# Attention 1 opens with a tile of keys in place of a value tile, and four value tiles, key tiles and weight quarters move behind and between its first score units

## The chip, the cores and the metric

The kernel runs on the 8 cores of one Trainium2 chip. Cores 0 to 3 are one die, cores 4 to 7 the other. Each core holds one batch and one quarter of its output rows, and computes everything that its own rows need; the cores exchange nothing and do not wait for each other. The time is the device time of the slowest core in microseconds (us). Engines are named as in the profile: PE (TensorE, matmuls), ACT (ScalarE), DVE (VectorE), POOL (GpSimd), SP (SyncE, which here only issues DMAs).

## What is computed

Four layers of attention and feed-forward follow each other on `x` (2 x 256 x 512), with a context `ctx` (2 x 512 x 512). The change lies at the seam of the second and the third of these steps:

```
x = x + L0_ffn(layernorm(x))          # silu(x Wg) * (x Wu), then Wd
x = x + L1_xattn(layernorm(x), ctx)   # attention 1

# L1_xattn: 32 heads of 128, 4 key/value heads
h = concat([ctx, latents])            # 512 + 256 rows
q = latents @ Wq ; k = h @ Wk ; v = h @ Wv
out = softmax(q k^T / sqrt(128)) @ v
return out @ Wo
```

## The kernel before

Every product with weights is done in three matmuls on a high and a low half of each operand (`mm3`, lines 701 to 703). ACT writes the high half (a rounded copy), and DVE or POOL writes the low half (source minus high). So a tile that PE makes in PSUM goes to ACT (`_hi`), then to DVE (`_lo`), and only then are tile and PSUM bank free. A weight block of 128 x 2048 is loaded by a DMA into `raw_A`, `raw_B` or `raw_C` (step `W`), copied by ACT (`HI`), and its low half is made by POOL (62.5% of the columns) and DVE (the rest) (`LO`). It may be done whole, or in halves or quarters.

The order of all this is one list of steps, written out by hand in functions such as `ffn_steps` and `attention1_steps`. Every engine walks the same list and issues its own part of each step, so an engine's order is the list's order. The steps that matter here are:

- `("GU", i)`, `("D", i)`: the gate/up and the down product of the feed-forward, i = 0 to 10. `D` of 10 waits for `inner` of `GU` 10, whose last piece (`inner_lo`) POOL makes. After it come `Yadd`, `bn` and `xn` on DVE (with `rstd` on POOL): the sum into `X` and the layer norm. `xnT` are the eight transposes of the result, after which the latents' part of `H` is there.
- `("V", m, 0)`: a value tile, rows 128 m to 128 m + 127 of context (m = 0 to 3) or latents (m = 4, 5); 12 matmuls of 512 columns, from `w_B` (`w_v2`).
- `("K", g, 0)`, `("K", g, 1)`: the keys of head g over the context (12 matmuls of 512 columns) and over the latents (12 of 256 columns), from `w_C` (`w_k2`).
- `("q", j, half)`: queries of two heads, 24 matmuls of 256 columns, from `w_A` (`w_q2`).
- For each of 64 units u: `S` (scores, 3 matmuls of 512 and 3 of 256 columns; DVE takes the row maximum and writes `nbias`), `X` (ACT: exponential), `R` (DVE: `rinv`; POOL: `prob` times `rinv`), `T` (PE: six transposes of `prob`; ACT `PT_hi`, DVE `PT_lo`). Four units later `PV` multiplies with the values, and `Wo` with the output weights.

In the loop over units PE runs `S` of u + 2, then `T` of u, then whatever filler the list puts in that turn (`q`, `K`, `PV`, `Wo`); at the end of the turn may stand a piece of a weight block and then `R` of u + 2. So POOL's `prob` of unit u + 2 is queued behind POOL's part of the weight piece of that turn.

A `HI` waits until every product issued ahead of it in the list is done, since it overwrites the weights which these read (line 1087 and the waits ahead of it). PE alternates between two PSUM banks for all tiles (`bank_g`), so a tile waits for the `_lo` of the tile two before it. `S` waits for the last keys of its head and its queries to be in SBUF.

Of the kernel before, what the change touches and what calls it, by code (L numbers as in the profile page):

```python
# [30 lines left out]
B, SQ, D = 2, 256, 512  # L31
# [3 lines left out]
KT = D // P  # L35
TT = SQ // P
CT = SC // P
KV = SC + SQ
KVT = KV // P
# [6 lines left out]
IT = -(-INTER // P)  # L46
# [82 lines left out]
def split(load, n=1):  # L129
    return [(k, load, i, n) for i in range(n) for k in ("HI", "LO")]  # L130


def loaded(slot, array, row):
    load = (slot, array, row)
    return [("W", load), *split(load)]
# [84 lines left out]
def followed(block, jobs):  # L220

    out = []
    for tt in range(tiles_of(block)):
        out += [*jobs[tt], ("bn", block, tt)]
    return out + [("xn", block, tt) for tt in range(tiles_of(block))]


def turned(block):
    return [("xnT", tt) for tt in range(tiles_of(block))]
# [8 lines left out]
def ffn_steps():  # L238
    def gu(i):
        return [*loaded("AB"[i % 2], "w_gu", i)] if i < IT else []  # L240

    def dn(i):
        return [*loaded(f"dn{i % 2}", "w_dn", i)] if i < IT else []

    out = [("begin",), *turned(1), *split(("dn0", "w_dn", 0)), *split(("B", "w_gu", 1)), ("context",), ("GU", 0), *gu(2), *dn(1), ("W", ("C", "w_k2", 0))]

    beside = [*[[("lows", kt)] for kt in range(KT)], *[split(("C", "w_k2", 0), 4)[2 * i:2 * i + 2] for i in range(4)], [("gate_split",)]]
    for i in range(IT - 1):
        out += [("GU", i + 1), *gu(i + 3)]
        out += beside.pop(0) if beside else []  # L250

        if i + 1 == IT - 2:
            out += [*loaded("B", "w_v2", 0)]
        if i + 1 == IT - 1:
            out += [*loaded("A", "w_q2", 0)]
        out += [("D", i), *dn(i + 2)]
    return out + [("V", 0, 0), ("D", IT - 1), *followed(2, [[("Yadd", tt)] for tt in range(TT)])]


def attention1_steps():  # L260


    units = 8 * GROUPS
    per_kv = units // KV_HEADS[2]

    def brought(load, n):

        parts = split(load, n)
        return [[("W", load), *parts[0:2]], *[parts[i:i + 2] for i in range(2, 2 * n, 2)]]

    out = [("begin",), ("V", 1, 0), ("V", 2, 0), *turned(2), ("V", 3, 0), ("K", 0, 0), *[("V", m, 0) for m in range(CT, KVT)],
           *loaded("B", "w_o2", 0), ("K", 0, 1), ("q", 0, 0), ("q", 0, 1),
           ("S", 0), ("S", 1), ("X", 0), ("R", 0), ("X", 1), ("R", 1), ("K", 1, 0)]
    pieces = brought(("A", "w_q2", 1), 2)
    for u in range(units - 2):
        j, r = divmod(u, 8)
        more = j + 1 < GROUPS
        out += [("S", u + 2), ("T", u), ("X", u + 2)]
        if r == 0 and j:
            out += [("PV", 2 * j - 1)]  # L280
        if r == 1 and j:
            out += [("Wo", 2)]
        if r == 2 and j:
            out += [("Wo", 3)]
        if r == 3 and more:
            out += [("q", j + 1, 0)]
        if u % per_kv in (per_kv - 6, per_kv - 4) and per_kv < u < units - per_kv:
            out += [("K", u // per_kv + 1, (u % per_kv - per_kv + 6) // 2)]
        if u == 0:
            out += [("K", 1, 1)]  # L290
        if r == 5:
            out += [("PV", 2 * j)]
        if r == 6:
            out += [*([("q", j + 1, 1)] if more else []), ("Wo", 0)]
        if r == 7:
            out += [("Wo", 1)]

        if r == 2 and j:
            pieces = brought(("B", "w_o2", j), 4)
        if r == 6 and j + 2 < GROUPS:  # L300
            pieces = brought(("A", "w_q2", j + 2), 4)
        if r == 6 and j + 2 == GROUPS:
            pieces = brought(("A", "w_ex", 0), 4)
        out += [*(pieces.pop(0) if pieces else []), ("R", u + 2)]

    return out + [("W", ("B", "w_ex", 1)), ("W", ("A", "w_ex", 2)), ("T", units - 2), ("Wo", 0), ("T", units - 1), ("Wo", 1), ("PV", 2 * GROUPS - 1),
                  *followed(3, [[("Wo", 2)], [("Wo", 3)]])]
# [103 lines left out]
def build_program(nc, ins, out, blocks=8):  # L411
    ctx = ExitStack()
    with ctx:  # L413
        sems = {}

        def sem(name):
            if name not in sems:
                sems[name] = ctx.enter_context(nc.semaphore(name))
            return sems[name]
# [8 lines left out]
        X = sb(ctx, "X", [P, TT, D])  # L428
# [138 lines left out]
        S = [flat[:, 1024 * i:1024 * i + KV] for i in range(2)]  # L567
# [128 lines left out]
        def _(pe):  # L696
            c = Counts()
# [37 lines left out]
            def do(step, block):  # L735
                k = step[0]
                if k in ("xnT", "xqT", "xT"):
                    tt = 0 if k == "xT" else step[1]
# [4 lines left out]
                    for kt in range(KT):  # L743
                        m = nc.tensor.transpose(t[:, kt * P:kt * P + P], xn[:, tt, kt * P:kt * P + P], ident[:, :])  # L744
# [13 lines left out]
                elif k == "qmm":  # L758
                    tt = step[1]
# [44 lines left out]
                elif k == "K":  # L804
                    _, g_, n = step
                    w_ = weights("C")
                    lo, hi = SPAN[n]
                    if n == 1 and g_ == 0:
                        pe.wait_ge(sem("t_done"), c.at("t_done"))
                    g = bank_g()  # L810
                    keys_done[g_] = c.at("g_done", 1)
                    for kt in range(KT):
# [845 lines left out]
```

## Time and profile before

| | |
|---|---|
| median of three runs | 760.73 us (758.77 to 760.78) |
| the profiled execution | 765.96 us |
| its span on the slowest core (5) | 764.1 us |
| spans of all cores | 751.3 to 764.1 us |
| PE busy | 675.1 us, 88% of the span |
| DVE, ACT, POOL busy | 62%, 45%, 35% |
| HBM traffic | 103 GB/s over the span |
| DMA of a 1 MB weight block, issue to landing | 6.1 us |

The span runs from the first to the last instruction of a core; the device time of the same execution is 1.9 us more. Start times below are us from a core's own first instruction. The granted clock of PE has two levels here, 2.4 and 1.2 GHz, so a mean of 0.81 over a stretch means that a part of it was run at 1.2 GHz. A bracket at the end of a timeline row is the idle time of that engine ahead of the instruction, and who ended it.

### The profile page before, as it was taken

To read this page: it belongs to the slowest core of one execution; us is meant where nothing else is said; L and a number is where in the kernel's file an instruction comes from. 1 tells how busy PE (TensorE), PEld (TensorE's weight loads), DVE (VectorE), ACT (ScalarE), POOL (GpSimd) and SP (SyncE) were. 2 spreads that over 40 slices of the span, in tenths; PEclk is the share of its full clock that TensorE was granted. 3 is DMA by queue.
4 is the path that set the end of the run, shared out by engine and by line. 5 is a ranking of instruction groups with operands and counts; after the bars stand their busy time and mean duration, and the time that the engine had idled before them with its cause. 6 is when DMAs were issued, how large, how long until landed. Compare 5 with 4: busy or idle time off the path is not lost. (4 is left out here: it accounts for less than half of the span.)

```text
span 764.1 us, 10222 instructions; the slowest of 8 cores (751.3 to 764.1 us)
## 1 busy us (share of the span) xinstructions
PE 675.1 (88%) x3771; PEld 567.2 (74%) x3771; DVE 473.6 (62%) x881; ACT 346.1 (45%) x744; POOL 263.8 (35%) x240
## 2 busy tenths in 40 slices
PE   4698898999999999999976999899999995589984
PEld 1587687888888888888865778678887884479552
DVE  6567636577767687777764686235553589546412
ACT  3355436466656565656642335336563463211000
POOL 2397614244433343334432482023231243120000
PEclk9799998999999999999998999989999999668875
DMA  7355400211111111111121541044333555369100
GB/s 216 129 175 183 165 1 13 99 57 56 55 56 56 56 56 56 56 56 56 56 67 56 197 175 57 10 171 151 111 111 111 167 192 192 148 195 327 63 1 7
DMA packets 15121, 79.49 MB, mean 104 GB/s; under 512 B 2272, under 2 KB 2400, under 8 KB 7904
## 3 DMA queue, kind: packets, MB, share of 16 engines
q1 hardware_dynamic: 15072, 78.84, 30.2%
q8 instruction: 31, 0.51, 0.3%
q14 instruction: 18, 0.15, 0.1%
HBM read 78.70 MB, written 0.13 MB: 103 GB/s over the span
## 5 line engine op out<-in xcount | busy, mean ns | idle before, releaser
L1512 POOL TENSOR_TENSOR w_B_lo<-raw_B,w_B_hi 128x320 fp32r<-128x320 f32 (+5 forms) x59 | 86.5, 1475 | 96.8 <-ACT w_B_hi L1087 96.8
L1562 POOL TENSOR_SCALAR prob<-prob,rinv 128x768 f32<-128x768 f32 x80 | 72.8, 912 | 113.0 <-DVE rinv L1360 113.0
L1512 POOL TENSOR_TENSOR w_A_lo<-raw_A,w_A_hi 128x320 fp32r<-128x320 f32 (+4 forms) x47 | 64.6, 1379 | 107.3 <-ACT w_A_hi L1087 107.3
L894 PE MATMUL banks<-ident,prob 128*128 128x128 f32 x480 | 69.0, 280 | 22.5 <-DVE PT_lo L1216 17.2
L1169 ACT ACTIVATE PT_hi<-banks 128x384 fp32r<-128x384 f32 x160 | 69.8, 489 | 30.0 <-PE banks L894 29.6
L1216 DVE TENSOR_TENSOR PT_lo<-banks,PT_hi 128x384 fp32r<-128x384 f32 x160 | 81.2, 548 | 1.9 <-ACT PT_hi L1169 1.7
L1162 ACT ACTIVATE prob<-banks,nbias 128x768 f32<-128x768 f32 x64 | 57.9, 906 | 46.7 <-DVE nbias L1355 46.7
L1350 DVE TENSOR_REDUCE top<-banks 128x1 f32<-128x768 f32 x80 | 75.5, 943 | 1.1 <-PE banks L703 1.0
L894 PEld LDWEIGHTS banks<-ident,prob 128*128 128x128 f32 x480 | 54.2, 142 | 28.6 <-issue 12.9
L1329 DVE TENSOR_TENSOR w_B_lo<-raw_B,w_B_hi 128x192 fp32r<-128x192 f32 (+4 forms) x57 | 51.7, 913 | 16.2 <-ACT w_B_hi L1087 15.4
L701 PE MATMUL banks<-KX_hi,QX_hi 128*128 128x512 f32 (+1 forms) x160 | 55.8, 349 | 0.0
L1087 ACT ACTIVATE w_B_hi<-raw_B 128x1024 fp32r<-128x1024 f32 (+2 forms) x59 | 50.6, 879 | 10.7 <-DMA raw_B<-in_w_xk 8.0
L701 PE MATMUL banks<-H_hi,w_A_hi 128*128 128x256 f32 x176 | 52.6, 299 | 3.0 <-issue 1.5
L703 PE MATMUL banks<-KX_hi,QX_lo 128*128 128x512 f32 (+1 forms) x160 | 54.3, 339 | 0.0
L702 PE MATMUL banks<-KX_lo,QX_hi 128*128 128x512 f32 (+1 forms) x160 | 54.2, 339 | 0.0
L701 PE MATMUL banks<-PT_hi,VX_hi 128*128 128x512 f32 (+1 forms) x144 | 53.0, 368 | 0.0
L703 PE MATMUL banks<-PT_hi,VX_lo 128*128 128x512 f32 (+1 forms) x144 | 51.1, 355 | 0.0
L702 PE MATMUL banks<-PT_lo,VX_hi 128*128 128x512 f32 (+1 forms) x144 | 51.0, 354 | 0.0
L702 PE MATMUL banks<-H_lo,w_A_hi 128*128 128x256 f32 x176 | 50.5, 287 | 0.0
L703 PE MATMUL banks<-H_hi,w_A_lo 128*128 128x256 f32 x176 | 50.5, 287 | 0.0
L1540 POOL TENSOR_TENSOR rstd<-var,neg_half 128x1 f32<-128x1 f32 x13 | 8.5, 658 | 101.8 <-DVE var L1247 101.8
L1087 ACT ACTIVATE w_A_hi<-raw_A 128x512 fp32r<-128x512 f32 (+2 forms) x47 | 37.8, 815 | 11.9 <-PE banks L703 5.6
(246 smaller groups left out, 1670.8 us busy)
## 6 DMA issues: line engine op xcount, KB each, us to landing
raw_B<-in_w_o SPq DMA_DIRECT2D x15, 1024.0 KB, 6.1
raw_A<-in_w_q SPq DMA_DIRECT2D x12, 1024.0 KB, 6.1
scale<-in_scale_w SPq DMA_DIRECT2D x6, 1024.0 KB, 9.0
raw_A<-in_w_ex SPq DMA_DIRECT2D x4, 1024.0 KB, 5.9
raw_B<-in_w_ex SPq DMA_DIRECT2D x4, 1024.0 KB, 6.0
raw_A<-in_w_gu SPq DMA_DIRECT2D x6, 512.0 KB, 3.2
raw_C<-in_w_k SPq DMA_DIRECT2D x3, 1024.0 KB, 6.9
raw_Q<-in_w_q SPq DMA_DIRECT2D x3, 1024.0 KB, 9.2
```

What stands on the lines that cost most here:

```text
L701: nc.tensor.matmul(o, a[0], b[0], start=start, stop=False)
L702: nc.tensor.matmul(o, a[0], b[1], start=False, stop=False)
L703: return nc.tensor.matmul(o, a[1], b[0], start=False, stop=stop)
L894: m = nc.tensor.transpose(t[:, m_ * P:m_ * P + P], probs(block, u)[:, kk:kk + P], ident[:, :])
L1087: copy(w[slot][0][:, at:end], raw[slot][:, at:end], ACT.Copy).then_inc(sem("hi_" + slot), 1)
L1162: copy(probs(block, u)[:, :], S[u % 2], ACT.Exp, bias=nbias[:, u % 4:u % 4 + 1], scale=scale, accum_out=rsum[:, u % 4:u % 4 + 1]).then_inc ...
L1169: copy(turned_probs(block, u, 0, half), src, ACT.Copy).then_inc(sem("hi"), 1)
L1216: tt_(dst, src, f32(hi_), ALU.subtract).then_inc(sem(done), 1)
L1329: tt_(w[slot][1][:, at:end], raw[slot][:, at:end], f32(w[slot][0][:, at:end]), ALU.subtract)\
L1350: nc.vector.reduce_max(top[:, u % 4:u % 4 + 1], S[u % 2], AX.X).then_inc(sem("s_max"), 1)
L1512: return nc.gpsimd.tensor_tensor(dst, src, f32(hi_), ALU.subtract)
L1562: nc.gpsimd.tensor_scalar(p[:, :], p[:, :], rinv[:, u % 4:u % 4 + 1], 1.0, ALU.mult, ALU.mult)\
```

## The change

The keys of head 0 over the context take the place of the first value tile in front of the last down product. Ahead of the first scores now stand that tile, the four value tiles of the context, the latents' keys of head 0 and the first half of the queries. Value tile 4 and the second half of the queries move behind `S` of 0 and 1, value tile 5 into turn u = 0, and the keys of head 1 into turns 1 and 4. The output weights (`w_o2`, slot B) are no longer split whole ahead of the scores, but in quarters in the turns u = 2 to 5, behind the two halves of the query weights (u = 0 and 1). Their DMA is issued from the same place in SP's queue. The wait for the context's low halves moves from the first value tile to the first keys.

```diff
-    return out + [("V", 0, 0), ("D", IT - 1), *followed(2, [[("Yadd", tt)] for tt in range(TT)])]
+    return out + [("K", 0, 0), ("D", IT - 1), *followed(2, [[("Yadd", tt)] for tt in range(TT)])]
...
-    out = [("begin",), ("V", 1, 0), ("V", 2, 0), *turned(2), ("V", 3, 0), ("K", 0, 0), *[("V", m, 0) for m in range(CT, KVT)],
-           *loaded("B", "w_o2", 0), ("K", 0, 1), ("q", 0, 0), ("q", 0, 1),
-           ("S", 0), ("S", 1), ("X", 0), ("R", 0), ("X", 1), ("R", 1), ("K", 1, 0)]
-    pieces = brought(("A", "w_q2", 1), 2)
+    out = [("begin",), ("V", 0, 0), ("V", 1, 0), *turned(2), ("V", 2, 0), ("K", 0, 1), ("q", 0, 0), ("V", 3, 0), ("W", ("B", "w_o2", 0)),
+           ("S", 0), ("S", 1), ("X", 0), ("R", 0), ("X", 1), ("R", 1), ("V", CT, 0), ("q", 0, 1)]
+    out_parts = split(("B", "w_o2", 0), 4)
+    pieces = [*brought(("A", "w_q2", 1), 2), *[out_parts[i:i + 2] for i in range(0, 8, 2)]]
+    beside = {0: [("V", CT + 1, 0)], 1: [("K", 1, 0)], 4: [("K", 1, 1)]}
...
-        if u == 0:
-            out += [("K", 1, 1)]
+        out += beside.get(u, [])
...
-                    if n == 1 and g_ == 0:
-                        pe.wait_ge(sem("t_done"), c.at("t_done"))
+                    if g_ == 0:
+                        pe.wait_ge(sem("ctx_lo"), KT) if n == 0 else pe.wait_ge(sem("t_done"), c.at("t_done"))
```

ACT's rows at the end of the feed-forward show the swap of the first tile; `KX` and `VX` are keys and values, and the table load is that of the exponential.

```order
 L1108 ACTIVATE inner_hi<-gated 128x256
 L1087 ACTIVATE w_A_hi<-raw_A 128x2048
-L1115 ACTIVATE VX_hi<-banks 128x512
+L1120 ACTIVATE KX_hi<-banks 128x512
 L1073 ACT_TABLE_LOAD
```

Nothing else moves there: the tile's copy still stands behind the copy of the query weights.

POOL's rows from the layer norm's `rstd` to turn u = 6, before:

```order
L1540 TENSOR_TENSOR rstd<-var,neg_half 128x1 x2
L1512 TENSOR_TENSOR w_B_lo<-raw_B,w_B_hi 128x1280
L1562 TENSOR_SCALAR prob<-prob,rinv 128x768 x2
L1512 TENSOR_TENSOR w_A_lo<-raw_A,w_A_hi 128x640
L1562 TENSOR_SCALAR prob<-prob,rinv 128x768
L1512 TENSOR_TENSOR w_A_lo<-raw_A,w_A_hi 128x640
L1562 TENSOR_SCALAR prob<-prob,rinv 128x768 x5
```

The same stretch of POOL after the change:

```order
L1540 TENSOR_TENSOR rstd<-var,neg_half 128x1 x2
L1562 TENSOR_SCALAR prob<-prob,rinv 128x768 x2
L1512 TENSOR_TENSOR w_A_lo<-raw_A,w_A_hi 128x640
L1562 TENSOR_SCALAR prob<-prob,rinv 128x768
L1512 TENSOR_TENSOR w_A_lo<-raw_A,w_A_hi 128x640
L1562 TENSOR_SCALAR prob<-prob,rinv 128x768
L1512 TENSOR_TENSOR w_B_lo<-raw_B,w_B_hi 128x320
L1562 TENSOR_SCALAR prob<-prob,rinv 128x768
L1512 TENSOR_TENSOR w_B_lo<-raw_B,w_B_hi 128x320
L1562 TENSOR_SCALAR prob<-prob,rinv 128x768
```

The piece of 1280 columns is gone from ahead of the first `prob`; quarters of 320 columns (two more follow) now stand between later ones, and the two halves of `w_A` stay ahead of the `prob` of units 2 and 3.

DVE's rows of turns u = 1 and u = 2 after the change:

```order
L1216 TENSOR_TENSOR PT_lo<-banks,PT_hi 128x3x128 x2
L1216 TENSOR_TENSOR KX_lo<-banks,KX_hi 128x512
L1329 TENSOR_TENSOR w_A_lo<-raw_A,w_A_hi 128x384
L1360 RECIPROCAL rinv<-rsum 128x1
L1350 TENSOR_REDUCE top<-banks 128x1
L1355 TENSOR_SCALAR nbias<-top 128x1
L1216 TENSOR_TENSOR PT_lo<-banks,PT_hi 128x3x128 x2
L1329 TENSOR_TENSOR w_B_lo<-raw_B,w_B_hi 128x192
L1360 RECIPROCAL rinv<-rsum 128x1
```

Before, neither `KX_lo` nor `w_B_lo` stood in these two turns: the keys of head 1 came ahead of turn 0 and in it.

## Rows read from the trace of the kernel before

**Rows 1.** The page: busy us of each engine, share of the span, instructions
```profile
PE 675.1 (88%) x3771; PEld 567.2 (74%) x3771; DVE 473.6 (62%) x881; ACT 346.1 (45%) x744; POOL 263.8 (35%) x240
```

**Rows 2.** PE by stretches, core 5: length, busy, granted clock, DMA share, GB/s
```profile
78.00:98.00 20.00, 16.75 (x76) 0.91 0.42 152
124.00:142.00 18.00, 14.43 (x84) 0.81 0.35 117
```

**Rows 3.** The same stretches, core 0
```profile
78.00:98.00 20.00, 16.75 (x74) 0.83 0.45 157
124.00:142.00 18.00, 13.86 (x98) 1.00 0.31 117
```

**Rows 4.** The first of these stretches, core 4
```profile
78.00:98.00 20.00, 16.77 (x83) 1.00 0.47 157
```

**Rows 5.** Timeline of PE, core 5, 84 to 96 us: start, length
```profile
84.32 0.76 PE L701 MATMUL banks<-w_B_hi,H_hi 128*128 128x512 f32 x1 [3.00 <-POOL w_B_lo L1512]
...
88.78 0.39 PE L701 MATMUL banks<-w_dn_hi,inner_hi 128*128 128x512 f32 x1
...
90.15 0.39 PE L701 MATMUL banks<-w_B_hi,H_hi 128*128 128x512 f32 x1
...
95.60 1.04 PE L744 MATMUL banks<-ident,xn 128*128 128x128 f32 x8
```

**Rows 6.** Timeline of DVE, core 5, around the last down product
```profile
87.50 0.96 DVE L1329 TENSOR_TENSOR w_A_lo<-raw_A,w_A_hi 128x768 fp32r<-128x768 f32 x1 [2.29 <-ACT w_A_hi L1087]
...
90.22 0.74 DVE L1307 SCALAR_TENSOR_TENSOR X<-banks,small,X 128x512 f32<-128x512 f32 x1
...
91.95 0.15 DVE L1247 TENSOR_SCALAR var<-mean_var 128x1 f32<-128x1 f32 x1
...
94.80 0.55 DVE L1258 TENSOR_SCALAR xn<-X,mean_var,rstd 128x512 f32<-128x512 f32 x1 [0.45 <-POOL rstd L1540]
```

**Rows 7.** Timeline of PE, core 1, the same place
```profile
82.66 0.50 PE L701 MATMUL banks<-w_B_hi,H_hi 128*128 128x512 f32 x1 [3.00 <-POOL w_B_lo L1512]
```

**Rows 8.** Timeline of DVE, core 1, the same place
```profile
87.33 0.74 DVE L1307 SCALAR_TENSOR_TENSOR X<-banks,small,X 128x512 f32<-128x512 f32 x1
```

**Rows 9.** Timeline of POOL, core 5
```profile
85.74 0.74 POOL L1512 TENSOR_TENSOR inner_lo<-gated,inner_hi 128x256 fp32r<-128x256 f32 x1 [1.47 <-ACT inner_hi L1108]
87.54 3.74 POOL L1512 TENSOR_TENSOR w_A_lo<-raw_A,w_A_hi 128x1280 fp32r<-128x1280 f32 x1 [1.07 <-ACT w_A_hi L1087]
...
128.52 1.91 POOL L1512 TENSOR_TENSOR w_A_lo<-raw_A,w_A_hi 128x640 fp32r<-128x640 f32 x1 [0.90 <-ACT w_A_hi L1087]
130.42 0.90 POOL L1562 TENSOR_SCALAR prob<-prob,rinv 128x768 f32<-128x768 f32 x1
```

**Rows 10.** Timeline of PE, core 5, the first units
```profile
122.69 0.39 PE L701 MATMUL banks<-KX_hi,QX_hi 128*128 128x512 f32 x1
...
124.32 0.47 PE L701 MATMUL banks<-KX_hi,QX_hi 128*128 128x512 f32 x1
...
127.68 0.88 PE L894 MATMUL banks<-ident,prob 128*128 128x128 f32 x6 [2.06 <-POOL prob L1562]
...
131.37 1.54 PE L894 MATMUL banks<-ident,prob 128*128 128x128 f32 x6 [1.18 <-POOL prob L1562]
...
136.80 0.39 PE L701 MATMUL banks<-KX_hi,QX_hi 128*128 128x512 f32 x1
...
174.65 0.92 PE L894 MATMUL banks<-ident,prob 128*128 128x128 f32 x6 [1.29 <-DVE PT_lo L1216]
```

**Rows 11.** Timeline of ACT, core 5: a key tile's copy, a weight half's
```profile
120.13 0.59 ACT L1120 ACTIVATE KX_hi<-banks 128x512 fp32r<-128x512 f32 x1
...
127.39 1.05 ACT L1087 ACTIVATE w_A_hi<-raw_A 128x1024 fp32r<-128x1024 f32 x1
```

**Rows 12.** Timeline of DVE, core 5: two quarters of a weight block
```profile
161.07 1.05 DVE L1329 TENSOR_TENSOR w_A_lo<-raw_A,w_A_hi 128x192 fp32r<-128x192 f32 x1
...
164.82 0.36 DVE L1329 TENSOR_TENSOR w_A_lo<-raw_A,w_A_hi 128x192 fp32r<-128x192 f32 x1
```

## The prediction

> **What bounds the kernel now.** I read the page first: PE is busy for 88% of the span, no other engine above 62% [rows 1]. So time can be won only where PE stands still or runs at the lower clock, and I went to the timeline of PE around the steps that the change touches. There are two such places.
>
> The first is the seam to attention 1. The first value tile begins at 84.32 us after 3.00 us of idleness, ended by POOL's low half of `w_B` [rows 5]. Behind such a hole the clock may fall: between 78 and 98 us the granted mean is 0.91 on core 5, 0.83 on core 0 and 1.00 on core 4 [rows 2 to 4]. At 1.2 GHz half the work is lost, so a mean of 0.91 over 20 us costs 20 x 0.09 = 1.8 us, and 0.83 costs 3.4. The same hole thus costs 0, 1.8 or 3.4 us more, by the core.
>
> The second is in the first units. `T` of 2 waits 2.06 us and `T` of 3 1.18 us for POOL's `prob`, and between 124 and 142 us the clock is 0.81 on core 5: 18 x 0.19 = 3.4 us [rows 2, 10]. About 0.6 of that lies in the second hole, where nothing ran anyway, which leaves 2.8. Core 0 kept its clock there [rows 3]. So core 5 loses 3.24 + 2.8 = 6.0 us at this place. What makes `prob` late is POOL's own order: the second half of `w_A_lo` runs from 128.52 for 1.91 us, `prob` of unit 3 behind it from 130.42 for 0.90, and `T` of 3 starts at 131.37 [rows 9, 10].
>
> **The change, part by part.** PE's work is the same: as many tiles, units and matmuls. Only the order moves, so the sum is one of waits.
>
> *The seam.* The keys need `w_C` and the context's low halves, both there since the feed-forward's middle, so the tile can start where the idleness began, at 84.32 - 3.00 = 81.3. Twelve matmuls of 512 columns at (90.15 - 88.78) / 6 = 0.228 us [rows 5] take 2.7 us, to 84.1. Then comes the last `D`, and now it waits: `inner_lo` ends on POOL at 85.74 + 0.74 = 86.5 [rows 9]. So the hole of 3.0 turns into one of 2.4 in front of `D`, which starts 2.3 us earlier than 88.78 and ends at 87.9, if the clock holds.
>
> Who waits for that is DVE's sum into `X` and the layer norm behind it, the chain to `xnT`. On core 5 the sum starts at 90.22 and `xnT` at 95.60, 5.4 us later [rows 5, 6]. The sum can't start 2.3 us earlier, since in front of it on DVE stand `w_A_lo`, which ends at 87.50 + 0.96 = 88.5, and the new tile's low half. How early it can be is shown by core 1, whose first tile ran at full clock: the sum started 87.33 - 82.66 = 4.7 us after that tile [rows 7, 8], against 90.22 - 84.32 = 5.9 on core 5. So the floor is 84.3 + 4.7 = 89.0: the gain is 1.2 us on a core like 5, and nothing on one like 1 or 4. `rstd` on POOL doesn't spoil it: it has to wait for `w_A_lo`, which ends at 87.54 + 3.74 = 91.3 [rows 9], and the variance, which is there 91.95 + 0.15 - 90.22 = 1.9 us behind the sum's start [rows 6], comes at about 90.9. `xnT` then starts at 94.4. The cover of PE, value tiles 0 and 1, is 24 x 0.228 = 5.5 us and ends at 93.4 at full clock. If the clock falls in the hole of 2.4, `D` and part of the tiles take up to twice as long and PE comes at 95.0 to 96: gain between 0.6 and -0.4. I put the seam at **0.8 us gained**, bounds -1.0 (a core that kept its clock and now loses it) and 2.0 (one like core 0, which gets 3.4 back down to the floor of DVE).
>
> *Ahead of the scores.* `K` over the latents is short, so the queries behind it wait some 0.2 us for a bank, as they do now; nothing changes. The cut of `w_B` is gone from ahead of `prob` 0, but POOL had nothing to do there, so it wins nothing by itself. Between `S` of 1 and `T` of 0 PE now has a value tile, half the queries and `S` of 2, some 6.5 us, in place of keys and `S` of 2, 3.8. Those 3.8 were already just enough. No gain.
>
> *`T` of 2.* `prob` of 2 stands on POOL behind the first half of `w_A_lo`, whose copy on ACT waits for the end of value tile 5. From there: tile's copy 0.59, `w_A_hi` 1.05, `w_A_lo` 1.91, `prob` 0.90 [rows 9, 11], with hand-overs 4.6 us. PE meanwhile has `S`, `T` (a unit is 124.32 - 122.69 = 1.63 [rows 10]), the keys of head 1 (2.7) and `S` (about 1.05): 5.4 us. The wait of 2.06 is gone, with 0.8 to spare. If the keys did not cover it, it would be back at 1.9.
>
> *`T` of 3.* The same chain of 4.6 us now hangs on the end of those keys, as their tile stands ahead of the second half of `w_A`. PE has until then `S` of 4, `T` of 2 and `S` of 5: 1.63 + 1.05 = 2.7. So here is a **new hole of 1.9 us**, where there were 1.18.
>
> *The quarters of `w_B`*, turns 2 to 5. POOL gets four pieces of 320 columns for the one of 1280, DVE four of 192, ACT four of 512. A turn's chain on DVE (maximum, `PT_lo`, quarter, `rinv`) grows from some 2.2 to 2.6 us, against 1.63 of PE, but turns 3 to 5 hold queries, keys and `PV`, over 8 us of filler. The price of a quarter on DVE is 0.36 us, or 1.05 where POOL's piece started just ahead of it [rows 12]; the latter I expect in turns 3 and 5, behind `QX_lo` and `OX_lo`. The wait that this leaves is at `T` of 5, about 0.3 us; bounds 0 and 2.1 (0.7 in each of three turns). The Trainium skill ("SBUF — State Buffer", Who interferes with whom) says that a VectorE instruction with two SBUF inputs and a GpSimd one that reads SBUF exclude each other, and that the second to issue waits for the whole of the first. By that rule all four quarters could pay the 0.7, 2.8 us on DVE, where the rows make it two of four; the sum would be worse by up to that 2.1.
>
> *DMAs.* The first `w_o2` block is issued where it was. The next one waits on SP for the last quarter's low half, now in turn 5; its first copy is in turn 10, five turns of at least 1.6 us with filler in most, against 6.1 us for such a load. Hidden; without that cover it would be a microsecond or two once.
>
> *Clock behind the new hole.* Core 5's clock fell around holes of 2.06 and 1.18 together, core 0's did not, and behind the 1.29 at 174.65 the six transposes took 0.92 against 1.54 at the low clock, so it held [rows 3, 10]. A single hole of 1.9 lies between. One fall costs 1.8 (the smallest step seen); I take 0.8, bounds 0 and 1.8.
>
> *Sum.* Units: 6.0 lost now, less 1.9 + 0.3 + 0.8 = 3.0, makes 3.0 gained. With the seam's 0.8: **3.8 us**. The profiled execution took 765.96 us (span 764.1), so it would take 762.2; it lies 0.7% above the median of the runs, and taken in proportion 760.73 becomes **757.0 us**. All later stages are driven by semaphores of the same list, so what is won here should stay won.
>
> **The rivals.**
> - *The clock falls in both new holes on the slowest core.* There are eight cores and the slowest counts. The seam then gives about 0, the units 6.0 - 1.9 - 0.3 - 1.8 = 2.0: 758.7. For it: 3.00 idle took the clock of cores 0 and 5. Against: both new holes are shorter, and the old ones are already in the 760.73.
> - *The hole at `T` of 3 barely costs and the clock holds.* 2.0 from the seam, 6.0 - 1.2 from the units: 6 to 7 us, 754.2. It needs the chain to be 0.7 shorter than the rows make it.
> - *The quarters crowd `T` of 4 to 6*, each 0.7: 757.0 + 2.1 = 759.1. For it the 1.05 [rows 12]; against it the filler of turns 3 to 5.
> - *Slower.* PE drops to 1.2 GHz in the hole before `D` and stays there until `xnT`. `D` and two value tiles are 30 x 0.228 = 6.8 us, doubled 13.7: `xnT` at 100.2, 4.6 later. With the least gain of the units, 2.0, that is +2.6: 763.3. It decides from 2.0 us lost, that is if more than 4.3 of the 6.8 us of work run at the low clock. Against it: after a longer hole core 5 lost only 1.8 and core 4 nothing.
>
> **How the numbers follow.** The forecast gets 0.51, the first rival 0.20, the second 0.15, the third 0.09, the fourth 0.05. About 0.3%, 2.3 us, is what a measurement of this kernel can tell from no change; that is a time under 758.4. The forecast and the second rival are faster, of the first rival 4 in 20 and of the third 3 in 9: 0.73 faster. The rest of these two, 0.22, is the same, 0.05 slower. The range reaches from 753.6, near the best case, to 759.7, where the seam's -1.0 meets the units' 2.0.
>
> **What the next profile would show.** Right: PE's first tile is keys near 81.3 with no wait on `w_B_lo`; a wait of about 2.4 for `inner_lo` before the last `D`; the sum into `X` near 89.0 and `xnT` between 94.4 and 95.2; no wait at `T` of 2; one of about 1.9 for `prob` at `T` of 3; at most some tenths at `T` of 4 to 6. Wrong would make it: waits of over 0.5 us at three or more of these `T`, a clock below 0.9 in the first 20 us behind the seam on most cores, or a change in the stretches after 200 us, for which I have no cause.

## The result and the profile after

The changed kernel took 754.24 to 757.32 us in its undisturbed executions. Against the kernel before on the same chip the ratio is **0.9941 [0.9918, 0.9964]**, which makes 756.2 us of 760.73; a second set on another chip, with only two executions of the changed kernel behind it, gave 0.9926 [0.9893, 0.9958]. The forecast was 757.0. In some executions certain cores stand at a granted clock of 0.81 for a long stretch, mostly some 160 us from 131 to 137 us on; such executions are left out of the ratio here, and of such a core only what lies ahead of that stretch is compared.

The page after: its head, and busy us of each engine.

```profile
span 753.7 us, 10234 instructions; the slowest of 8 cores (749.8 to 753.7 us)
...
PE 663.0 (88%) x3771; PEld 558.4 (74%) x3771; DVE 474.1 (63%) x884; ACT 345.9 (46%) x747; POOL 264.2 (35%) x243
```

The profiled execution took 755.55 us, 10.4 less than that of before. That is more than the ratio says, because the one shown for before was itself late: its die of cores 4 to 7 spent 616 to 619 us behind the first units, where its other die and the changed kernel spend 609 to 614. Far from the change, between 600 and 740 us, core 5 had a clock of 0.83 then:

```profile
600.00:740.00 140.00, 115.70 (x627) 0.83 0.53 175
```

and has 0.88 now, where core 0 also stands:

```profile
600.00:740.00 140.00, 108.53 (x608) 0.88 0.49 160
```

So the totals of two profiles can't price this change. I use distances between landmarks that every core has: from the start of the last down product but one, to DVE's sum into `X`, to ACT's first copy of the layer norm's transposes (**the seam**), and from that copy to its first copy of `OX` (**the units**). The far ends are rows of ACT, core 5, before:

```profile
96.29 1.09 ACT L1102 ACTIVATE H_hi<-banks 128x512 fp32r<-128x512 f32 x2
...
145.10 0.60 ACT L1174 ACTIVATE OX_hi<-banks 128x512 fp32r<-128x512 f32 x1 [2.37 <-PE banks L703]
```

The same two rows after:

```profile
96.41 1.08 ACT L1102 ACTIVATE H_hi<-banks 128x512 fp32r<-128x512 f32 x2
...
140.62 0.60 ACT L1174 ACTIVATE OX_hi<-banks 128x512 fp32r<-128x512 f32 x1 [1.33 <-PE banks L703]
```

The down product stood at 79.70 before and stands at 80.24 after, so on core 5 the seam went from 16.59 to 16.17 us and the units from 48.81 to 44.21.

| us, eight cores | before | after |
|---|---|---|
| to the sum into `X` | 9.28 to 11.39 | 9.32 to 9.35 |
| the seam | 14.99 to 17.70 | 15.89 to 16.20 |
| the units | 46.81 to 49.05 | 44.18 to 44.40 |
| seam and units | 63.9 to 65.6 | 60.2 to 60.6 |

The last row falls by 3.4 to 5.0 us by core, 4.3 in the mean, against 4.5 by the ratio. In the mean of the eight cores the seam gives 0.1 of this and the units 4.2. PE on core 5 after; the bracket is the hole:

```profile
83.80 0.39 PE L701 MATMUL banks<-H_hi,w_C_hi 128*128 128x512 f32 x1
...
87.22 0.77 PE L701 MATMUL banks<-w_dn_hi,inner_hi 128*128 128x512 f32 x1 [2.57 <-POOL inner_lo L1512]
...
95.72 1.03 PE L744 MATMUL banks<-ident,xn 128*128 128x128 f32 x8
...
124.26 0.81 PE L894 MATMUL banks<-ident,prob 128*128 128x128 f32 x6
...
127.88 0.87 PE L894 MATMUL banks<-ident,prob 128*128 128x128 f32 x6 [1.75 <-POOL prob L1562]
...
141.45 0.82 PE L894 MATMUL banks<-ident,prob 128*128 128x128 f32 x6
...
170.19 0.92 PE L894 MATMUL banks<-ident,prob 128*128 128x128 f32 x6 [1.29 <-DVE PT_lo L1216]
```

Against [rows 5, 10]: the 3.00 ahead of the first tile became 2.57 ahead of the last down product; 2.06 and 1.18 at `T` of 2 and 3 became nothing and 1.75. The six transposes behind the 1.75 take 0.87 us, not 1.54: the clock held. PE by stretches, core 5:

```profile
78.00:98.00 20.00, 17.18 (x81) 0.91 0.41 157
110.00:140.00 30.00, 28.25 (x180) 1.00 0.10 36
124.00:142.00 18.00, 16.25 (x112) 1.00 0.17 59
```

All eight cores have 0.91 in the first of these stretches and 1.00 in the other two. Before it was 1.00 on three, 0.91 on three and 0.83 on two in the first; between 110 and 140 us six stood at 0.89. DVE around the last down product, to lay beside [rows 6]:

```profile
88.11 0.96 DVE L1329 TENSOR_TENSOR w_A_lo<-raw_A,w_A_hi 128x768 fp32r<-128x768 f32 x1 [2.28 <-ACT w_A_hi L1087]
88.98 0.68 DVE L1216 TENSOR_TENSOR KX_lo<-banks,KX_hi 128x512 fp32r<-128x512 f32 x1
89.58 0.74 DVE L1307 SCALAR_TENSOR_TENSOR X<-banks,small,X 128x512 f32<-128x512 f32 x1
...
94.15 0.55 DVE L1258 TENSOR_SCALAR xn<-X,mean_var,rstd 128x512 f32<-128x512 f32 x1 [0.44 <-POOL rstd L1540]
```

### The profile page after: what moved, and what is told of

Its sections match the earlier page's. It is cut to its first block and busy times, and to the rows that moved or that the text cites. A ratio compares the mean times of both kernels' runs of the same rounds, so it can differ in the third digit from the quotient of the medians.

```text
span 753.7 us, 10234 instructions; the slowest of 8 cores (749.8 to 753.7 us)
## 1 busy us (share of the span) xinstructions
PE 663.0 (88%) x3771; PEld 558.4 (74%) x3771; DVE 474.1 (63%) x884; ACT 345.9 (46%) x747; POOL 264.2 (35%) x243
## 5 line engine op out<-in xcount | busy, mean ns | idle before, releaser
L1087 ACT ACTIVATE w_B_hi<-raw_B 128x512 fp32r<-128x512 f32 (+2 forms) x62 | 51.1, 845 | 11.6 <-DMA raw_B<-in_w_xk 7.3
```

What stands on the lines that cost most here:

```text
L1087: copy(w[slot][0][:, at:end], raw[slot][:, at:end], ACT.Copy).then_inc(sem("hi_" + slot), 1)
```

## The experiments

The theory: two separate gains, a small one at the seam and a larger one in the units, the latter from the cover that the keys of head 1 give `T` of 2 and from the clock that this keeps. Rivals: one part does all of it; the quarters of `w_B`, not the keys, do it; the seam's gain is eaten by the clock. The expectations call the seam landmark the distance to the layer norm's copy, `H_hi`, and the units landmark that to `OX`.

**The seam alone** (the kernel before, with only the first tile exchanged):

```diff
-    return out + [("V", 0, 0), ("D", IT - 1), ...
+    return out + [("K", 0, 0), ("D", IT - 1), ...
-    out = [("begin",), ("V", 1, 0), ("V", 2, 0), *turned(2), ("V", 3, 0), ("K", 0, 0), ...
+    out = [("begin",), ("V", 1, 0), ("V", 2, 0), *turned(2), ("V", 3, 0), ("V", 0, 0), ...
...
```

> Only the seam of the change: keys (0, 0) ahead of the last D, value tile 0 in their old place, the opening and the units as before. Theory (most of the gain comes from the order around the first units): the sum into X starts 9.3 us after the D ahead of it on every core, the first copy of the transposes 15.9 to 16.2 us after that D (before 15.0 to 17.7), with a wait of 2.57 for inner_lo; the units keep their holes of 2.06 and 1.18 (or 1.76) and the 46.8 to 49 us from that copy to the first copy of OX. Time 0 to 1 us under before, ratio 0.999. Rival (the first tile is what pays, since its 3.00 us are gone): 2.5 to 3 us under before, ratio 0.996.

Measured: sum 9.33 to 9.35, seam 15.96 to 16.21, clock 0.91 on all eight cores, hole 2.55 to 2.58: the seam of the changed kernel. The units stay at 46.7 to 48.8. By the landmarks this edit wins 0.6 us in the mean of the cores (64.1 for seam and units, against 64.7 before). The ratio, 0.9935 [0.9883, 0.9987], says more, some 5 us, and the 0.999 that was expected lies just outside it. The landmarks show nothing of the kind up to the first copy of `OX`; where the rest comes from stays open. So this ratio can't separate the seam's share from the whole gain, and only the landmarks decide here.

**The units alone** (the changed kernel, with the value tile back in front):

```diff
-    return out + [("K", 0, 0), ("D", IT - 1), ...
+    return out + [("V", 0, 0), ("D", IT - 1), ...
-    out = [("begin",), ("V", 0, 0), ("V", 1, 0), *turned(2), ("V", 2, 0), ("K", 0, 1), ...
+    out = [("begin",), ("V", 1, 0), ("V", 2, 0), *turned(2), ("K", 0, 0), ("K", 0, 1), ...
```

> Only the units' side: value tile 0 stays ahead of the last D as before, keys (0, 0) stand behind the transposes, everything from there as changed. Theory: 44.2 us from the first copy of the transposes to the first copy of OX on every core, one hole of 1.76 at T of 3, clock 1.00; the seam as before (15.0 to 17.7 us, hole of 3.00 for w_B_lo). Time 4 us under before, ratio 0.994 to 0.995. Rival (the seam pays): within 1 us of before, ratio 0.999.

This first set gives no ratio, so the kernel was timed again:

> The units' side alone again, for a ratio: theory 0.994 to 0.996, with 44.2 to 44.4 us in the units; no more than 0.3% from the changed kernel. Rival (the seam is half of the gain): 0.997 or more.

Measured in both: units 44.24 to 44.42 on all sixteen cores, one hole of 1.75, clock 1.00 from 110 to 140 us; seam 14.97 to 17.76, hole 3.0, as before. Ratio **0.9942 [0.9922, 0.9961]**, the whole change's own. So the units are the gain that both the landmarks and the ratio show, and the seam adds nothing that this interval can see.

**The cover taken from `T` of 2**: keys of head 1 in turn 3 instead of turn 1.

```diff
-    beside = {0: [("V", CT + 1, 0)], 1: [("K", 1, 0)], 4: [("K", 1, 1)]}
+    beside = {0: [("V", CT + 1, 0)], 3: [("K", 1, 0)], 4: [("K", 1, 1)]}
```

> The changed kernel with the keys (1, 0) in turn 3 and not in turn 1: the same work, but nothing between S and T of turns 1 and 2. Theory: holes of 1.9 at T of 2 and of about 2.2 at T of 3 (4.1 in place of 1.76), and the clock falls in them on most cores, as before the change: 46.6 us from transposes' copy to OX with the clock held, 48.5 without; 2.5 to 4.5 us over the changed kernel, as slow as before. Rival (the later halves and quarters of weights and the shorter opening are what paid, and the place of the keys does not matter): within 0.5 us of the changed kernel, 44.2 to 44.7 us.

PE, core 2 of this kernel, the two holes:

```profile
122.88 0.87 PE L894 MATMUL banks<-ident,prob 128*128 128x128 f32 x6 [1.75 <-POOL prob L1562]
...
126.56 0.88 PE L894 MATMUL banks<-ident,prob 128*128 128x128 f32 x6 [1.74 <-POOL prob L1562]
```

The hole at `T` of 2 is back, at 1.75 where 1.9 was worked out, and the one at `T` of 3 is 1.75 as in the changed kernel, not the 2.2 expected. The units take 46.2 to 46.7 us on cores 0, 1, 6 and 7. So the keys in turn 1 are the cover, worth about 2.0 us.

The expectation that the clock falls in the two holes on most cores failed: between 120 and 130 us, through and behind both holes, it is 1.00 on all eight. The 47.3 to 47.5 us of cores 2 to 5 have another reason. Their clock goes to 0.81 at 132 to 133 us, 5 to 7 us behind the last hole, and stays there until about 295 us, while PE is busy nearly throughout. Core 2 and then core 0 by stretches:

```profile
120.00:130.00 10.00, 6.51 (x49) 1.00 0.22 75
150.00:290.00 140.00, 138.24 (x734) 0.81 0.14 50
```

```profile
120.00:130.00 10.00, 6.74 (x48) 1.00 0.31 107
150.00:290.00 140.00, 136.12 (x836) 1.00 0.17 61
```

So this run does not show that the keys' cover keeps the clock: without it the clock held too, behind holes of 1.75. In the kernel before, and with the seam alone, the hole at `T` of 2 was 2.0 to 2.1 long, and the clock fell behind it on six and on seven cores of eight. For the same stretch at 0.81 this kernel's ratio, 1.0206 [1.0184, 1.0228], is not the price of the edit.

**The second half of `w_A` ahead of the keys of turn 1**, to test what the hole at `T` of 3 hangs on:

```diff
-        out += beside.get(u, [])
+        out += [*(pieces.pop(0) if u == 1 else []), *beside.get(u, [])]
...
-        out += [*(pieces.pop(0) if pieces else []), ("R", u + 2)]
+        out += [*(pieces.pop(0) if pieces and u != 1 else []), ("R", u + 2)]
```

> The changed kernel with the second half of w_A split ahead of the keys (1, 0) in turn 1, so its copy no longer waits for that tile. Theory: POOL's w_A_lo starts as soon as prob of 2 is done, T of 3 waits 0.2 to 0.5 us in place of 1.76, 42.7 to 43.2 us from transposes' copy to OX, 1.3 us under the changed kernel. Rival (the hole is made by POOL's throughput, 0.9 + 1.9 us per unit, not by the tile in front of the copy): the hole stays at 1.3 or more, under 0.5 us gained.

The hole is 0.95 to 0.97, about half of the 1.75, not 0.2 to 0.5. The units take 43.4 to 43.6 us (44.1 on core 3), 0.8 less than in the changed kernel and not the 1.3 expected. The ratio is 0.9951 [0.9914, 0.9989]; two of its six executions, 767.0 and 767.5 us, had two cores at a mean clock of 0.91, and the other four took 758.6 to 759.9 us. ACT of this kernel, core 5, shows what remains:

```profile
121.30 0.90 ACT L1162 ACTIVATE prob<-banks,nbias 128x768 f32<-128x768 f32 x1 [0.98 <-DVE nbias L1355]
122.10 0.19 ACT L1162 ACTIVATION_READ_ACCUMULATOR prob<-banks,nbias 128x1 f32 x1
122.19 1.05 ACT L1087 ACTIVATE w_A_hi<-raw_A 128x1024 fp32r<-128x1024 f32 x1
```

The piece no longer waits for the keys, but for the exponential (`X`) that stands ahead of it on ACT.

**`w_B` split whole ahead of the scores.** In this kernel value tiles 4 and 5 are computed from the output weights, since the split overwrites slot B before they run.

```diff
-... ("V", 3, 0), ("W", ("B", "w_o2", 0)),
+... ("V", 3, 0), *loaded("B", "w_o2", 0),
-    out_parts = split(("B", "w_o2", 0), 4)
-    pieces = [*brought(("A", "w_q2", 1), 2), *[out_parts[i:i + 2] for i in range(0, 8, 2)]]
+    pieces = brought(("A", "w_q2", 1), 2)
```

> The changed kernel with the first block of w_B (output weights) split whole ahead of the scores, as it was, in place of quarters in turns 2 to 5. Theory (the tiles' places pay, the quarters only keep out of the way): hole at T of 3 stays at 1.75, 44.0 to 44.6 us from transposes' copy to OX, within 0.3 us of the changed kernel. Rival (the quarters pay: the whole block holds up POOL and DVE in front of prob of 0): T of 0 or T of 1 waits 1 us or more, 45.5 us or more.

I had overlooked those two tiles. PE, core 5 (this file's line numbers are one lower):

```profile
113.80 0.80 PE L700 MATMUL banks<-w_B_hi,H_hi 128*128 128x512 f32 x1 [4.12 <-POOL w_B_lo L1511]
```

Value tile 4 now waits 4.12 us for the split, the clock falls behind that hole on all eight cores, the units take 49.7 to 51.0 us, and the gain is gone: 0.9997 [0.9965, 1.0029]. The hole at `T` of 3 stays 1.75. With those two tiles behind it the whole split holds up value tile 4, so this run can't say whether the quarters also win something by themselves. It shows that they, or some other split behind these tiles, are what lets value tiles stand behind the first scores at all.

**The cover between `S` of 1 and `T` of 0 taken away**: value tile 4 and the second half of the queries ahead of the scores again.

```diff
-... ("V", 3, 0), ("W", ("B", "w_o2", 0)),
-           ("S", 0), ("S", 1), ("X", 0), ("R", 0), ("X", 1), ("R", 1), ("V", CT, 0), ("q", 0, 1)]
+... ("V", 3, 0), ("W", ("B", "w_o2", 0)), ("V", CT, 0), ("q", 0, 1),
+           ("S", 0), ("S", 1), ("X", 0), ("R", 0), ("X", 1), ("R", 1)]
```

> The changed kernel with value tile 4 and the second half of the first queries ahead of the scores again; turns 0 to 5 as changed. Between S of 1 and T of 0 only S of 2 is left as cover, 1.05 us, where before the change there were 3.8, just enough, and now 6.5. Theory (a wait is hidden by the tiles on PE between a unit's S and its T): T of 0 waits 2.6 to 3.0 us for prob of 0, T of 3 its 1.75 as before; 46.8 to 47.4 us from transposes' copy to OX where the clock holds, up to 2 more where it falls. 2.5 to 4.5 us over the changed kernel. Rival (scores that start earlier pay, the tiles behind them don't): scores start 5.5 us later here, so 5 us over the changed kernel, or no loss at all if their start does not matter; T of 0 waits under 1 us.

PE, core 4:

```profile
116.53 0.47 PE L701 MATMUL banks<-KX_hi,QX_hi 128*128 128x512 f32 x1 [2.53 <-ACT prob L1162]
...
130.29 0.88 PE L894 MATMUL banks<-ident,prob 128*128 128x128 f32 x6 [1.75 <-POOL prob L1562]
```

The wait of 2.53 stands at `S` of 2, not at `T` of 0: that `S` needs the PSUM which the exponential of unit 0 has still to read. The units take 47.1 us on this core, whose clock held, 2.9 more than in the changed kernel and inside the 46.8 to 47.4 expected. So the tiles behind the first scores are cover too, and the rival that only an earlier start of the scores pays is out: it asked for 5 us or for nothing. On cores 1, 2, 3 and 5 the clock fell behind the 2.53, and the units take 48.6 to 49.9. Core 0 (48.1) stood at 0.81 from 136 us on, cores 6 and 7 (53.7 and 52.4) from ahead of the seam; hence this ratio too, 1.0204 [1.0169, 1.0239], is not the price of the edit.

**`w_B` split one product later** at the seam, behind the up product of the last block:

```diff
         if i + 1 == IT - 2:
-            out += [*loaded("B", "w_v2", 0)]
+            out += [("W", ("B", "w_v2", 0))]
         if i + 1 == IT - 1:
-            out += [*loaded("A", "w_q2", 0)]
+            out += [*split(("B", "w_v2", 0)), *loaded("A", "w_q2", 0)]
```

> The changed kernel with the split of w_B (value weights) behind GU 10 in the list in place of behind GU 9; its DMA is issued as before. Theory (the hole before D is made by inner_lo, which is late since DVE's w_dn_lo takes 3.4 us beside POOL's 1280 columns of w_B_lo and POOL is busy with it): w_dn_lo 0.7 to 1.4 us, no wait at D, the sum into X 6.5 to 7.2 us after the D before (9.34), a new wait of 1 to 1.6 for w_B_lo at value tile 0, first transposes' copy 13.0 to 13.6 us after that D (16.2, or 14.6 with the clock held), 2.5 to 3 us gained. Rival (the clock and the layer norm's chain through POOL's w_A_lo set it): under 1 us gained, since rstd still stands behind w_A_lo.

The hole ahead of `D` is gone and one of 1.1 to 1.2 stands ahead of value tile 0, for `w_B_lo`; the clock is 1.00 between 78 and 98 us on all eight cores. The seam takes 13.19 to 13.30 us, as expected, 2.9 less than the changed kernel. But the units then take 45.0 to 45.1 us on the six cores at full clock, 0.8 more than in the changed kernel, so that 2.1 us are won in both and not 2.5 to 3. PE, core 1, shows where the 0.8 stands:

```profile
90.88 0.60 PE L744 MATMUL banks<-ident,xn 128*128 128x128 f32 x4
91.78 0.66 PE L744 MATMUL banks<-ident,xn 128*128 128x128 f32 x4 [0.29 <-DVE xn L1258]
92.47 0.47 PE L701 MATMUL banks<-w_B_hi,H_hi 128*128 128x512 f32 x1
```

PE now comes so early that the second four transposes wait for the second `xn`: the eight take 1.59 us from the first to the value tile behind them, against 0.79 in the changed kernel. The landmark of the seam is the copy of the first four and doesn't see it. The sum comes at 8.22 to 8.33, not the 6.5 to 7.2 expected. DVE, core 1:

```profile
77.89 0.81 DVE L1329 TENSOR_TENSOR w_dn_lo<-raw_dn,w_dn_hi 128x512 fp32r<-128x512 f32 x1 [1.01 <-ACT w_dn_hi L1087]
...
83.39 2.70 DVE L1329 TENSOR_TENSOR w_A_lo<-raw_A,w_A_hi 128x768 fp32r<-128x768 f32 x1 [0.90 <-ACT w_A_hi L1087]
```

POOL, same kernel and core, what ran beside the second:

```profile
81.57 3.70 POOL L1512 TENSOR_TENSOR w_B_lo<-raw_B,w_B_hi 128x1280 fp32r<-128x1280 f32 x1 [1.06 <-ACT w_B_hi L1087]
```

DVE's `w_A_lo` ends 0.8 us behind POOL's piece, which ends at 85.27, as the `w_dn_lo` of the changed kernel ends 0.55 behind it. Neither ends ahead of POOL's, and both end behind it by somewhat less than they take with nothing beside them (0.96 and 0.81). This set gives no ratio.

**Both places mended.** First the later `w_B` with the second half of `w_A` in turn 1 ahead of its exponential:

```diff
-        out += [("S", u + 2), ("T", u), ("X", u + 2)]
+        out += [("S", u + 2), ("T", u), *(pieces.pop(0) if u == 1 else []), ("X", u + 2)]
...
-        out += [*(pieces.pop(0) if pieces else []), ("R", u + 2)]
+        out += [*(pieces.pop(0) if pieces and u != 1 else []), ("R", u + 2)]
```

> Two of these moves: the split of w_B behind GU 10, and the half of w_A in turn 1 ahead of X; the split of w_A (first queries) stays ahead of the last D. Theory: PE's own work from the keys to the transposes is the bound, so w_A in POOL ahead of rstd costs nothing more: 13.0 to 13.6 us, 42.7 to 43.0 us in the units, 4.3 us under the changed kernel. Rival: rstd behind w_A_lo holds the transposes 0.5 us or more over the other kernel.

Measured: 0.9853 [0.9785, 0.992], seam 13.2 (13.7 on core 5), units 43.6 to 43.7, not the 42.7 to 43.0 expected: the second four transposes wait here as with `w_B` later alone. Then the same with the split of `w_A` moved behind value tile 0 (the lines against the changed kernel, without those of turn 1):

```diff
-            out += [*loaded("A", "w_q2", 0)]
+            out += [*split(("B", "w_v2", 0)), ("W", ("A", "w_q2", 0))]
...
-    out = [("begin",), ("V", 0, 0), ("V", 1, 0), ...
+    out = [("begin",), ("V", 0, 0), *split(("A", "w_q2", 0)), ("V", 1, 0), ...
...
```

> Three moves on the changed kernel: the split of w_B behind GU 10, the split of w_A (first queries) behind value tile 0, and the second half of the next w_A in turn 1 ahead of X. Theory: seam as in the kernel with w_B later alone, 12.9 to 13.4 us to the transposes' copy; sum into X at 5.8 to 6.2; T of 3 waits 0.2 to 0.5 in place of 1.76 (0.95 with the half ahead of the keys only), 42.7 to 43.0 us from there to OX. 4.5 us under the changed kernel, ratio to before 0.988. Rival: w_A_lo now ends too late, and the first queries wait 1 us or more for it; gain under 3 us.

Measured: **0.9857 [0.981, 0.9904]**, 751.87 to 753.12 us in all six runs, against 754.24 for the best of the changed kernel, which was timed on another chip. Sum 5.7, seam 13.2, units 42.8 to 42.9 us; seam and units together 56.0 to 56.1, against 60.2 to 60.6 in the changed kernel and 56.8 to 57.3 with `w_A` in its old place. So the last move won 0.8 us, at the second four transposes. The rival of the run before, that these are held up by 0.5 us or more with `w_A` in its old place, thus came true, with DVE's sum into `X` 2.5 us later there (8.2 against 5.7). PE, core 5, all that is left:

```profile
85.52 0.50 PE L701 MATMUL banks<-w_B_hi,H_hi 128*128 128x512 f32 x1 [1.14 <-POOL w_B_lo L1512]
...
121.93 0.92 PE L894 MATMUL banks<-ident,prob 128*128 128x128 f32 x6 [0.32 <-DVE PT_lo L1216]
```

The same core by stretches:

```profile
78.00:98.00 20.00, 18.53 (x97) 1.00 0.35 122
110.00:140.00 30.00, 29.68 (x191) 1.00 0.17 54
```

**The changed kernel again**, on the chip of the units alone:

> The changed kernel again, on this chip beside the others. Ratio to before 0.992 to 0.996; 15.9 to 16.2 us from the D before the hole to the first transposes' copy (14.6 where the clock holds), 44.2 to 44.4 us from there to OX, on every core. If the clock's falls were a matter of the chip or the day, some core would fall in the 1.76 at T of 3.

Measured: 0.9926 [0.9893, 0.9958]. The seam is 16.06 to 16.23 on seven cores and 14.58 on core 4, behind the same hole of 2.57. The units take 44.2 to 44.4 us on three of the eight cores and 44.7 on core 4, which had won 1.6 at the seam and gives 0.5 back while its second four transposes wait. On cores 2, 3, 6 and 7 they take 45.1 to 45.3, so "on every core" failed. Core 2:

```profile
110.00:130.00 20.00, 18.25 (x119) 1.00 0.06 15
135.00:290.00 155.00, 153.23 (x819) 0.81 0.15 54
```

The hole of 1.75 on this core ends at 127.46, and the clock stays at 1.00 until 131.9; then it goes to 0.81 and stays there until about 292. On the other three it does the same from 132 to 134 us. No core went to 1.2 GHz behind the 1.75.

## Why the prediction came out right, and which terms were off

**The seam, 0.8 forecast.** What was worked out from DVE held: the floor of the sum, 89.0 for a down product at 79.70, is 9.3 behind it, and 9.32 to 9.35 is what all cores show; the sum was won by 1.2 on core 5. The hole ahead of `D` is 2.57 for 2.4. The term that was mis-sized is the clock behind it. On core 5 `xn` ended at 94.70, but PE's transposes began only at 95.72, behind a `D` and the first matmuls of value tile 0 that had run at 1.2 GHz. Where the clock held behind this hole (core 4 above, core 3 with the piece ahead of the keys, core 0 with the keys in turn 3) the seam took 14.58 to 14.60 us; where it fell, 16.2. So the fall costs 1.6 at this landmark and 1.1 in seam and units together (59.3 on core 4 above, against 60.4), and in the profile of the changed kernel it came on every core, where I had set something between it and none. Core 5 won 0.4; cores 1, 3 and 4, whose clock had held before, lost 0.9 to 1.1 each, about the bound of -1.0; core 0 won 1.5, inside the bound of 2.0. The seam made the cores alike more than it made them fast.

**`T` of 2, no wait.** So it came on all cores, and with the keys taken away 1.75 was back for 1.9.

**`T` of 3, a hole of 1.9.** 1.75. I built it from instruction lengths plus hand-overs; core 0 of the kernel before, whose clock held, had shown this very chain at the same `T`:

```profile
129.67 0.88 PE L894 MATMUL banks<-ident,prob 128*128 128x128 f32 x6 [2.05 <-POOL prob L1562]
...
133.36 0.87 PE L894 MATMUL banks<-ident,prob 128*128 128x128 f32 x6 [1.76 <-POOL prob L1562]
...
140.05 0.92 PE L894 MATMUL banks<-ident,prob 128*128 128x128 f32 x6 [0.33 <-DVE PT_lo L1216]
```

A core at full clock is the cleaner place to read a chain from.

**The clock behind it, 0.8 reserved.** It held on all eight cores, and on sixteen more with the units alone: the term was 0. The fall to 0.81 on four cores of the second profile comes 4 us or more later and lasts past 290 us, also where PE never waits; I don't count it to this term.

**The quarters, 0.3 at `T` of 5.** No wait came at `T` of 4, 5 or 6. The prices on DVE were as read from [rows 12]: 0.36 in turns 2 and 4, 1.05 in turns 3 and 5, on core 5:

```profile
128.24 0.36 DVE L1329 TENSOR_TENSOR w_B_lo<-raw_B,w_B_hi 128x192 fp32r<-128x192 f32 x1 [0.65 <-ACT w_B_hi L1087]
...
132.77 1.05 DVE L1329 TENSOR_TENSOR w_B_lo<-raw_B,w_B_hi 128x192 fp32r<-128x192 f32 x1
...
136.79 0.36 DVE L1329 TENSOR_TENSOR w_B_lo<-raw_B,w_B_hi 128x192 fp32r<-128x192 f32 x1
...
141.86 1.05 DVE L1329 TENSOR_TENSOR w_B_lo<-raw_B,w_B_hi 128x192 fp32r<-128x192 f32 x1
```

The filler of these turns hid them. A third hole of before, the 0.33 for `PT_lo` in the last row of core 0 above (0.32 on core 5), I had not counted; it is gone as well.

**The sum.** Units on core 5: the 6.0 lost before, plus that 0.32, less 1.75, is 4.6, and 4.60 was measured, where I had 3.0 after reserves of 0.8 and 0.3 that were not needed. The match to 0.03 is luck in part. The holes, 3.24 and 0.32 less 1.75, are 1.8 of it and are measured; the 2.8 for the clock is an estimate. On cores 0 and 6, whose clock had held, the holes account for 2.4 of the 2.8 and 2.6 won, and the other 0.2 to 0.5 I can't assign. If core 5 has that rest too, its fall cost 2.3 to 2.6 us. Nor does the keys' place explain why the clock no longer falls, since it held with them away. That cause stays open; the rows show only that no hole over 1.76 is left there. With the seam core 5 gained 5.0 for a forecast 3.8. The first rival (the clock falls in both new holes) came true at the seam only; the second (6 to 7 us) had 4.8 for the units, right to 0.2, but from a hole of 1.2 at `T` of 3 that was 1.75, and the seam wrong; the third, the quarters, and the slower one did not come. That the forecast of 757.0 lies within 0.8 us of the 756.2 is thus in part luck: an understated gain of the units (3.0 for 4.2 in the mean of the cores) and an overstated one at the seam (0.8 for 0.1) offset each other, and core 5, from which I worked, was at the upper end of what the cores won.

## What to carry to other kernels

Put independent PE work between a score and the transposes that wait for its softmax: one tile of 2.7 us there covered a hole of 1.75 to 2.06. On the cores where the clock had fallen behind the old holes, the whole new order gave some 2.3 to 2.8 us more, by estimate. Put the pieces of a weight block ahead of tiles and exponentials in the list when their slowest engine feeds the next step, since a copy on ACT waits for all that stands before it. Where cores differ by their clock, compare the distances between the same landmarks on all cores, and price a chain on a core whose clock held.

## What the runs showed of the hardware

**The same hole costs differently by core.** Behind the 3.0 us before value tile 0, 24 core profiles (the kernel before and the units alone, twice) show a mean of 1.00, 0.91 or 0.83 between 78 and 98 us, and the seam takes about 15.0, 16.6 or 17.7 us with them. Behind the 2.57 ahead of the last `D` the clock fell on seven or all eight cores in each of six profiles. Behind 2.0 to 2.1 at `T` of 2 it fell on six cores (before) and on seven (the seam alone), behind the 4.12 of the whole split on all eight, and behind the 2.53 at `S` of 2 on four of the six cores that stood at full clock there. Behind 1.75 alone no core went to 1.2 GHz, in 40 core profiles (the changed kernel and the units alone, twice each, and `w_B` later), nor did one behind two such holes 3.7 us apart (eight). What decides on a given core stays open.

**A long stretch at 0.81 is something else.** It came at 131 to 137 us on cores 2 to 5 with the keys in turn 3, on cores 2, 3, 6 and 7 of the changed kernel's second profile, on cores 4 and 5 with `w_B` later and on cores 0 to 3 with the cover behind `S` of 1 away. It ended at 288 to 298 us on all of them, so it lasted about 160 us each time, with PE busy nearly throughout. Inside it matmuls of 512 columns start every 0.26 us, evenly, against 0.23 at full clock and 0.43 behind the hole of 2.57, at 1.2 GHz. So here a mean of 0.81 is not a part of the stretch at 1.2 GHz, as it is between 124 and 142 us in [rows 2]; only a finer cut in time tells the two apart. In the changed kernel's first profile all eight cores stood at 1.00 from 200 to 400 us with as much work. It starts 4 to 7 us behind the last hole where it comes, and whether the hole has a part in it is open.

**One large piece on POOL stops DVE.** The root of the seam's hole is visible in two rows of DVE and POOL in the changed kernel, core 5. DVE:

```profile
81.99 3.44 DVE L1329 TENSOR_TENSOR w_dn_lo<-raw_dn,w_dn_hi 128x512 fp32r<-128x512 f32 x1
```

POOL:

```profile
81.16 3.72 POOL L1512 TENSOR_TENSOR w_B_lo<-raw_B,w_B_hi 128x1280 fp32r<-128x1280 f32 x1 [0.54 <-ACT w_B_hi L1087]
...
86.35 0.72 POOL L1512 TENSOR_TENSOR inner_lo<-gated,inner_hi 128x256 fp32r<-128x256 f32 x1 [1.48 <-ACT inner_hi L1108]
```

The same `w_dn_lo` takes 0.81 us with POOL's piece moved behind it. POOL's piece ends at 84.88, and DVE's ends 0.55 us later. `gated` stands behind it on DVE and `inner_lo`, which PE waits for, behind that on ACT and POOL, so 2.6 us of blocking reach PE almost whole. The Trainium skill ("SBUF — State Buffer", Who interferes with whom) says that a VectorE instruction with two SBUF inputs and a GpSimd one that reads SBUF exclude each other, and that the order of issue decides which of them waits. These rows agree: 0.81 against 3.44, and 0.36 against 1.05 for a quarter. In each of these pairs on core 5 DVE was the one to wait where POOL had started first, if only by 0.04 us. POOL's rows beside the first two quarters above:

```profile
128.29 1.04 POOL L1512 TENSOR_TENSOR w_B_lo<-raw_B,w_B_hi 128x320 fp32r<-128x320 f32 x1 [0.46 <-ACT w_B_hi L1087]
...
132.73 0.87 POOL L1512 TENSOR_TENSOR w_B_lo<-raw_B,w_B_hi 128x320 fp32r<-128x320 f32 x1 [2.51 <-ACT w_B_hi L1087]
```

At 128.24 DVE was first and took 0.36, and POOL took 1.04; at 132.73 POOL was first and took 0.87, and DVE took 1.05.
